# Attention: two heads of a pair on the two halves of TensorE's rows, products issued by pairs

**Trace summary.** One profiled execution on the slowest core, in us unless ns is written; L12 is line 12 of the kernel. 1 busy time (PEld: TensorE's weight loads), 2 busy tenths in 40 slices (PEclk: granted clock), 3 DMA queues, 4 the chain that ended last, 5 costly groups with the idle time before them and its releaser, 6 DMA issues. The chain is left out here.

```text
span 1674.3 us, 27128 instructions
## 1 busy us (share of the span) xinstructions
PE 1496.1 (89%) x8424; PEld 990.0 (59%) x8424; DVE 1125.2 (67%) x2282; ACT 917.3 (55%) x1702; POOL 448.1 (27%) x412
## 2 busy tenths in 40 slices
PE   3887999999999999999999999986948988999994
PEld 2435545546555555555654655444337878999974
DVE  4736678778778778868877786845526744555566
ACT  3351566656666656656665665651625544555544
POOL 6013032023013103202301300001003543666664
PEclk9697999999999999999999999995978889999997
DMA  3616545564365445455445634507023433777662
GB/s 117 114 55 120 121 98 104 118 116 95 71 148 119 74 89 131 82 126 112 95 108 112 119 53 95 100 1 137 3 100 121 167 116 113 130 156 150 124 187 97
DMA packets 103989, 179.80 MB, mean 107 GB/s; under 512 B 14144, under 2 KB 59840, under 8 KB 101824
## 3 DMA queue, kind: packets, MB, share of 16 engines
q1 hardware_dynamic: 89280, 159.09, 42.3%
q0 software_dynamic: 14592, 19.41, 6.5%
HBM read 98.09 MB, written 79.30 MB: 106 GB/s over the span
## 5 line engine op out<-in xcount | busy, mean ns | idle before, releaser
L509 DVE TENSOR_REDUCE nm<-ps_max 128x1 f32<-128x512 f32 x1024 | 647.3, 683 | 172.9 <-PE ps_max L694 158.1
L469 ACT ACTIVATE prob<-ps_sc 128x512 f32<-128x512 f32 x1024 | 557.7, 597 | 329.5 <-PE ps_sc L707 314.6
L707 PE MATMUL ps_sc<-qk 128*128 128x512 f32 x1024 | 452.9, 446 | 46.0 <-DMA qk<-mst 29.3
L694 PE MATMUL ps_max<-qk 96*128 96x512 f32 x1024 | 428.3, 428 | 24.3 <-DVE nm L509 13.0
L707 PEld LDWEIGHTS ps_sc<-qk 128*128 128x128 f32 x1024 | 194.2, 191 | 340.2 <-ACT prob L469 279.3
L724 PE MATMUL ps_out<-prob,va 128*32 128x512 f32 x2048 | 276.2, 612 | 3.1 <-ACT prob L469 2.8
L694 PEld LDWEIGHTS ps_max<-qk 96*128 96x128 f32 x1024 | 203.7, 200 | 75.6 <-DVE nm L509 40.7
L1458 PE MATMUL ps_gu<-x2f,we 128*128 128x256 f32 (+1 forms) x1344 | 223.2, 321 | 3.2 <-ACT sg L1123 2.4
L1458 PEld LDWEIGHTS ps_gu<-x2f,we 128*128 128x128 f32 x1344 | 189.8, 191 | 21.0 <-ACT sg L1123 2.8
L351 POOL TENSOR_TENSOR rstd<-mv,eps 128x2 f32<-128x2 f32 x32 | 6.3, 197 | 645.7 <-DVE mv L578 645.7
L1458 PE MATMUL ps_dn<-we,hf 128*128 128x256 f32 x864 | 126.4, 304 | 11.7 <-DVE totals L1432 10.1
(11 more groups left out here) (146 smaller groups left out, 1484.1 us busy)
## 6 DMA issues: line engine op xcount, KB each, us to landing
qk<-hbm_self SPq DMA_DIRECT2D x192, 128.0 KB, 5.4
hbm_self<-stage SPq DMA_DIRECT2D x16, 1024.0 KB, 4.0
qk<-hbm_cq SPq DMA_DIRECT2D x96, 128.0 KB, 5.0
qk<-hbm_ck SPq DMA_DIRECT2D x96, 128.0 KB, 5.5
slots_x<-zeros SPq DMA_DIRECT2D x8, 1360.0 KB, 5.8
xs<-slots_x SPq DMA_DIRECT2D x40, 272.0 KB
weraw<-w_moe SPq DMA_DIRECT2D x11, 768.0 KB
hbm_ck<-stage SPq DMA_DIRECT2D x8, 1024.0 KB, 4.3
```

The lines of the kernel that those rows point to most:

```text
L469: nc.scalar.activation(prob[:, s % 2, j, :], ps_sc[:, (HG * s + j) % NSC, :], ACT.Exp, scale=HD ** -0.5).then_inc(exp_done[a], 1)
L509: nc.vector.tensor_reduce(nm[:, g % 2, r:r + 1], ps_max[:, n % NMX, :], axis=AX.X, op=ALU.max, negate=True).then_inc(max_done[a], 1)
L694: nc.tensor.matmul(ps_max[:, n % NMX, :], qk[0:96, 0, h, P * c:P * c + P], qk[0:96, 1, h, :], start=True, stop=True).then_inc(smax_done[a], 1)
L707: nc.tensor.matmul(ps_sc[:, n % NSC, :], qk[:, 1, h, P * c:P * c + P], qk[:, 0, h, :], start=True, stop=True).then_inc(st_done[a], 1)
```

**Timings so far.**

| | before |
|---|---|
| median of 3 runs | 1681.1 us (1673.11 to 1683.45) |
| profiled execution | 1676.23 us, span 1674.3 us |
| TensorE matmul busy | 1496.1 us (89%) |
| VectorE busy | 1125.2 us (67%) |
| ScalarE busy | 917.3 us (55%) |
| GpSimd busy | 448.1 us (27%) |
| maximum on VectorE, 128x512, x1024 | 647.3 us busy, 683 ns each |
| exponential on ScalarE, 128x512, x1024 | 557.7 us busy, 597 ns each |
| score product, x1024 | 452.9 us busy, 446 ns each |
| maximum's product, x1024 | 428.3 us busy, 428 ns each |

**Computes.**

```python
scale = 1.0 / np.sqrt(hd).astype(np.float32)
attn = jnp.einsum('bhtd,bhsd->bhts', q, k) * scale
attn = jax.nn.softmax(attn, axis=-1)
out = jnp.einsum('bhts,bhsd->bhtd', attn, v)
...
score = jnp.einsum('bhqd,bhkd->bhqk', qh, kh) * scale
attn = jax.nn.softmax(score, axis=-1)
out = jnp.einsum('bhqk,bhkd->bhqd', attn, vh)
...
x = _layernorm(x + _L0_attn_ref(x, L0_attn_Wqkv, L0_attn_Wout), axis=-1)
x = _layernorm(x + _L0_xattn_ref(x, ctx_1024, ctx_1024, ...), axis=-1)
x = _layernorm(x + _L0_ffn_ref(x, ...), axis=-1)
```

**Change tried.**

`qk` has half the columns: the even head of a pair lies in partitions 0 to 47, the odd one in 64 to 111, with their rows of maxima and ones behind them (48, 49 and 112, 113). Score products read 50 rows and maxima 48 rows of one half, instead of 128 and 96. TensorE's order within a step becomes two scores, two maxima, output product, two scores, two maxima, jobs; maxima alternate between the heads of a pair, over all four token blocks of a pair of heads. Each load of the stack and of the rows of maxima is split in two, one for each half. The fills of `qk` at the start become smaller.

```diff
-        qk = sb("qk", [P, 2, H, T], F32R)
+        qk = sb("qk", [P, 2, H // 2, T], F32R)
...
+        def place_of(n):
+
+            g, u, i = n // (HG * TT), n // TT % HG, n % TT
+            return i % 2, 2 * g + u // 2, 2 * (u % 2) + i // 2
...
                 for part in (HI, LO):
-                    row = 96 + part
-                    sp.dma_start(
-                        qk[row:row + 1, 0, HG * g:HG * g + HG, :].rearrange("o h (c q) -> o (h c) q", q=P).bitcast(F32),
-                        mst[:, g % 2, part, :].bitcast(F32)).then_inc(mrow_in[a][g % 2], 16)
+                    for par in range(2):
+                        row, of = SIDE * par + NPROD + part, slice(2 * TT * par, 2 * TT * par + 2 * TT)
+                        sp.dma_start(
+                            qk[row:row + 1, 0, 2 * g:2 * g + 2, :].rearrange("o h (c q) -> o (h c) q", q=P).bitcast(F32),
+                            mst[of, g % 2, part, :].bitcast(F32)).then_inc(mrow_in[a][g % 2], 16)
...
-                        sp.dma_start(qk[HD * r:HD * r + HD, s, HG * g:HG * g + HG, :].bitcast(F32),
-                                     src.rearrange("(h d) t -> d h t", d=HD)).then_inc(stack_in[a][g], 16)
+                        for par in range(2):
+                            row = SIDE * par + HD * r
+                            sp.dma_start(qk[row:row + HD, s, 2 * g:2 * g + 2, :].bitcast(F32),
+                                         src.rearrange("(h y d) t -> y d h t", y=2, d=HD)[par]).then_inc(stack_in[a][g], 16)
...
-            nc.gpsimd.memset(qk[0:96, 1, :, :].bitcast(F32), 0.0).then_inc(consts, 1)
...
-            nc.scalar.activation(qk[96:P, 1, :, :].rearrange("p h t -> p (h t)"), one[96:P, :].to_broadcast([P - 96, H * T]),
+            nc.scalar.activation(qk[96:P, 1, :, :].rearrange("p h t -> p (h t)"), one[96:P, :].to_broadcast([P - 96, H // 2 * T]),
...
-            nc.vector.memset(qk[:, 0, :, :].bitcast(F32), 0.0).then_inc(w_ready, 1)
+            nc.vector.memset(qk[32:SIDE, 1, :, :].bitcast(F32), 1.0).then_inc(w_ready, 1)
...
-                (a, b), g, r = inst, n // (HG * TT), n % (HG * TT)
+                (a, b), g = inst, n // (HG * TT)
+                par, pair, c = place_of(n)
+                r = 2 * TT * par + TT * (pair % 2) + c
...
-                nc.tensor.matmul(ps_max[:, n % NMX, :], qk[0:96, 0, h, P * c:P * c + P], qk[0:96, 1, h, :],
+                nc.tensor.matmul(ps_max[:, n % NMX, :], qk[rows, 0, pair, P * c:P * c + P], qk[rows, 1, pair, :],
                                  start=True, stop=True).then_inc(smax_done[a], 1)
...
-                nc.tensor.matmul(ps_sc[:, n % NSC, :], qk[:, 1, h, P * c:P * c + P], qk[:, 0, h, :],
+                rows = slice(SIDE * (h % 2), SIDE * (h % 2) + NPROD + 2)
+                nc.tensor.matmul(ps_sc[:, n % NSC, :], qk[rows, 1, h // 2, P * c:P * c + P], qk[rows, 0, h // 2, :],
                                  start=True, stop=True).then_inc(st_done[a], 1)
...
-                        if cur:
+                        if cur and j % 2 == 0:
                             scores(cur, prv, s, j)
-                        if ahead:
+                            scores(cur, prv, s, j + 1)
+                        if ahead and j % 2:
+                            scores_max(*ahead[j - 1])
                             scores_max(*ahead[j])
```

More of the change, by code:

```diff
@@ L27 @@
 EPS = 1e-5
+SIDE = 64
+NPROD = 3 * HD
 HI, LO = 0, 1
@@ L263, in half @@
                 if h == SECOND and isinstance(k, int) and k == -1:
-                    sp.wait_ge(consts, 7)
+                    sp.wait_ge(consts, 6)
                     sp.wait_ge(w_hi, 1)
@@ L318, in _ @@
             nc.gpsimd.memset(zeros[:, :], 0.0).then_inc(consts, 1)
-            nc.gpsimd.memset(qk[0:96, 1, :, :].bitcast(F32), 0.0).then_inc(consts, 1)
-            pool.wait_ge(consts, 7)
+            pool.wait_ge(consts, 6)
             pool.wait_ge(consts_dma, 48)
@@ L387, in mrow_wait @@
                 a, b = inst
-                act.wait_ge(mrow_in[a][g % 2], b * 64 + (g // 2) * 32 + 32)
+                act.wait_ge(mrow_in[a][g % 2], b * 128 + (g // 2) * 64 + 64)
             def head_outputs(inst, before, g):
@@ L499, in maximum @@
             def maximum(inst, before, n):
-                (a, b), g, r = inst, n // (HG * TT), n % (HG * TT)
+                (a, b), g = inst, n // (HG * TT)
+                par, pair, c = place_of(n)
+                r = 2 * TT * par + TT * (pair % 2) + c
                 dve.wait_ge(smax_done[a], b * NMAX + n + 1)
-                if r == 0:
+                if n % (HG * TT) == 0:
                     if g >= 2:
@@ L605, in _ @@
             pe.wait_ge(w_ready, 2)
-            pe.wait_ge(consts, 7)
+            pe.wait_ge(consts, 6)
             pe.wait_ge(w_hi, 1)
@@ L685, in scores_max @@
             def scores_max(inst, before, n):
-                (a, b), h, c = inst, n // TT, n % TT
+                (a, b), g = inst, n // (HG * TT)
+                par, pair, c = place_of(n)
+                rows = slice(SIDE * par, SIDE * par + NPROD)
                 if n % (HG * TT) == 0:
-                    pe.wait_ge(stack_in[a][h // HG], b * 96 + 96)
+                    pe.wait_ge(stack_in[a][g], b * 192 + 192)
                 if n >= NMX:
@@ L705, in scores @@
                 if c == 0 and j == 0:
-                    pe.wait_ge(mrow_in[a][g % 2], b * 64 + (g // 2) * 32 + 32)
-                nc.tensor.matmul(ps_sc[:, n % NSC, :], qk[:, 1, h, P * c:P * c + P], qk[:, 0, h, :],
+                    pe.wait_ge(mrow_in[a][g % 2], b * 128 + (g // 2) * 64 + 64)
+                rows = slice(SIDE * (h % 2), SIDE * (h % 2) + NPROD + 2)
+                nc.tensor.matmul(ps_sc[:, n % NSC, :], qk[rows, 1, h // 2, P * c:P * c + P], qk[rows, 0, h // 2, :],
                                  start=True, stop=True).then_inc(st_done[a], 1)
```

**Estimate beforehand.** The prediction took TensorE as attention's limit, busy 765 of 800 us. From 1681 us it took 155 for pairs, added 105 for later rows of maxima and took 3 for smaller fills: 1628 us, range 1560 to 1700.

**Outcome.** Change in run time: +5.9%.

The changed kernel took 1781.1 us (median of 10 runs, 1761.71 to 1791.01) against 1679.74 us of the kernel before (10 runs); the ratio is 1.0587, 95% interval 1.055 to 1.0624. It is slower by about 100 us. Medians are over all executions of a kernel, ratios and their intervals over its fast ones alone. The profiled execution took 1776.73 us.

The account below looks back on a forecast made before the run.

Parts of the forecast that it names:

- The two halves work at once: Score and maxima products in attention: two products, each on half the rows, were expected to run at the same time.
- A pair at 0.27 us: Two products sharing TensorE's rows in attention: estimated at 0.27 us instead of 0.47, since both weight loads go in turn.
- the 205 us of the sum: Gain in attention before give-backs: 0.2 us from each of four pairs a step, 205 us over 256 steps.
- A step of 3.65 to 3.7 us, 155 us kept: Attention's step of four scores and four maxima, about 4.29 us before, shortens to this, keeping 155 us after give-backs.
- the next limit: VectorE in attention: its 3.37 us of work a step allows no step shorter than that.
- 105 us for later rows: Maxima's rows in attention: four issues a group instead of two, less time to hide them; 1.6 us more a group.
- The other ground that was given: The single step that hides the transfers of the maxima's rows shrinks by 0.6 us.
- the strongest way to the other side: Doubled stack transfers delay maxima's rows; 3 us wait, 1 us slow clock per group, near 1710 us; slower over 1%: 0.17.

**Why the prediction was wrong.**

The prediction was 1628 us in a range of 1560 to 1700, faster with a chance of 0.67. Measured were 1781 us, slower by 5.9%.

**The main cause of the outcome.** The rows of maxima are sent in four transfers a group instead of two, TensorE waits for the last, and its clock falls after many of these waits. With two transfers again and all else of the change kept, the kernel took 1690 us (1658 to 1706): 91 of the 101 us were gone. In the kernel before, four transfers instead of two cost 63 us alone (1741 us). The matmuls' waits for these rows rose from 29.3 to 92.5 us in the changed kernel. What should have paid for that, two products sharing the rows, paid nothing in the end: it was worth some 61 us at nearly full clock, and TensorE's clock, which is low for longer with products over half the rows, took them back. For single products that effect on the clock is shown: the kernel before with 50 and 48 rows per product, nothing else new in its order or its transfers, took 1915.5 us at a clock of 0.78 in attention, against 1680 us at 0.96. For the pairs it is concluded from the clock of attention, which stayed at 0.84 to 0.87 when the waits were nearly gone; with two transfers it was 0.98 from 300 to 1100 us, but 0.69 before and 0.57 after.

**The step that failed.** The prediction counted 155 us as kept by working in pairs. With the rows of maxima sent in two transfers the pairs brought none of it (1690 against 1680 us), a miss of 165 us by the medians. Some 94 us of it are the step, which was longer than taken even at a clock of 0.98, and some 71 us are the clock, for which the sum had no term; both are estimates, worked out below.

**The two halves work at once: right.** Both products of a pair start together, and the busy time of the scores' products fell from 452.9 to 353.1 us. The Trainium skill, "TensorE: Matmul & The Clock Gate", Part 3, "The mechanism", says that matmuls in different row groups start some 4 ns apart and run side by side; the trace agrees, with one row of 0.50 us for the two products of a pair.

**A pair at 0.27 us: mis-sized.** It took 0.33 us, where two single products took 0.47. Over 1,024 pairs of scores and of maxima that is 0.14 x 1024 = 143 us at full clock instead of the 205 us of the sum.

**A step of 3.65 to 3.7 us, 155 us kept: wrong.** With two transfers, between 300 and 1100 us and at a clock of 0.98, 790 scores took 800 us, 4.05 us a step; the kernel before took 4.29 us at 0.99. So the pairs were worth 61 us there, 94 us less than the 155. TensorE was busy for 0.32 us less of a step (82 us over 256 steps, not the 143 of the pairs; why is open) and idle for 0.08 us more: the scores' products waited 38.5 us for a free bank instead of 16.6. VectorE, which the prediction took for the next limit, was busy for 652 of the 800 us and did not set the step.

**105 us for later rows: the issues right, the size near in part by luck.** Each transfer took 0.63 us to issue, and four of them 2.68 us; TensorE's waits grew by 63 us, and its whole idle time in attention by 70 us (97 to 167 us). Sent with two transfers, the change gets back 91 us, more than the waits, since the clock of attention goes from 0.83 to 0.87. The other ground that was given, a shorter step that hides the transfers less, does not show: with two transfers the waits are 17.8 us, below the 29.3 us before.

**The clock: put at nothing.** The sum had no term for it; the strongest way to the other side named it, as something that follows a wait of over 2 us and costs 1 us a group. Such falls are in the trace: idle for 2.88 us, then some 4 us at half clock. What the prediction lacked is that the same wait costs more with half the rows. In the kernel before, a wait of 2.34 us was followed by some 3.5 us at 1.2 GHz and one of 2.22 us by none. In the kernel with half rows and no pairs a wait of 2.04 us was followed by 20 us at 1.2 GHz, with a matmul running all that time, and its waits for the rows are fewer than before (12.2 us). With the rows sent one step earlier the waits of the changed kernel fell to 24.3 us, yet the clock of that execution was 0.86 and the time 1721 us. The Trainium skill, "TensorE: Matmul & The Clock Gate", Part 1, "What's actually happening", says that the gate follows how busy TensorE has been, and the Trainium skill, the same page, "Why this matters for your kernels", advises against long idle gaps between matmuls. The falls after waits agree with that; the 20 us at half clock do not, if busy is read as the profile's busy time, and the measurement decides: matmuls without a break, those of scores and maxima over 50 and 48 rows, stayed at the lower level.

**What the clock cost.** Eight products over all rows put into each wait raised the clock of the changed kernel from 0.83 to 0.94 and made it 45 us faster, at 1736 us, despite 512 products more. With two transfers the pairs would be 61 us ahead at a clock like the old one and ended 10 us behind, which leaves some 71 us, an estimate from these two numbers, for the stretches at half clock: in the first 300 us that kernel ran at 0.69 and did 140 scores where the kernel before did 168.

**The strongest other way.** The 1710 us given for it came from 3 us of wait and 1 us of slow clock a group; with the 155 us kept, its own terms give 1718 us or more (1681 - 158, plus 192 us of wait less the 29 already there, plus half of 64 us). The waits were shorter than that (92.5 us over 64 groups, 1.4 us each), and they did not come from the stack's doubled transfers, which stayed when the waits fell to 17.8 us. The pairs kept less, and the clock cost more.

**What to carry to other kernels.**

Rows padded with zeros are not waste when they cost no time: at full clock a product over 50 rows and one over 128 rows follow the next after the same 0.23 us, and with the same order and transfers only the wide ones kept the clock (0.96 against 0.78). Before TensorE's rows are shared, look how often the clock already falls and whether anything else keeps the array filled. A change that splits a transfer which an engine waits for pays for most of each further issue in waiting (two issues of 0.63 us more, 1.0 us more wait a group here), and more where the clock falls after the wait; one transfer over two separate rows did the same work.

**What was not expected of the hardware.**

The clock at 1.2 GHz through 20 us of unbroken matmuls, about half of that time over 50 and 48 rows, and through 30 us with 28.35 us busy in the changed kernel, was not expected. Nor was what the stack's transfers did: split in two, each for 16 partitions and two heads, they land in 2.3 us instead of 5.4, and the queue's transfers, of the same size in all (159 MB), take 28.4% of the 16 engines' time instead of 42.3%. The cause of that wasn't tried, and no run shows what it is worth in time.
